# A pair's result fold moved one fill earlier in TensorE's order, in a two-layer cross-attention kernel

## The chip, the core and the metric

The kernel runs on one NeuronCore of a Trainium2 chip. Its engines are TensorE (PE in the profile: matrix products out of SBUF into PSUM; PEld is its weight loads), VectorE (DVE), ScalarE (ACT), GpSimd (POOL) and SyncE (SP, which issues transfers). Each engine works through its own instructions in order, and engines wait for each other on semaphores. The metric is the device time of one execution in microseconds (us).

## The reference

Two cross-attention layers are applied one behind the other to x (4 batches, 256 positions, 160 columns) with a context of 1601 tokens of 256 columns. Each layer has 20 heads of 8 columns. Cut to what matters here:

```python
def layer_0(x, ctx):                       # layer 1 has the same frame
    q, k, v = heads(x @ w_q), heads(text @ w_k), heads(text @ w_v)
    probs = softmax(q @ k.T / sqrt(8))     # 256 x 1593 for each batch and head
    out_text = merge_heads(probs @ v)
    out_ip = merge_heads(masked_attention_over_8_extra_tokens(q, ip))
    return (out_text + out_ip) @ w_out + b_out + x
```

Layer 1 needs more of its text probabilities: `probs @ ctx` for every head, whose length decides a part of the extra tokens' scores. That makes layer 1 by far the longer one.

## The kernel before

After a first part (projections, splitting of keys and queries into bf16 parts, about the first 217 us), the function `attend` goes through 80 pairs of heads: 4 batches of 10 pairs in layer 0 (pairs 0 to 39), then the same in layer 1 (pairs 40 to 79). TensorE's order is written out by hand as a loop over steps s. A step has 15 fills, p = 0 to 14, and each fill is one use of a PSUM buffer of two banks. There are three such buffers, `ps_x`, `ps_y` and `ps_t`, taken in turn, so a fill can start only when the fill three places before it has been read out.

- Fills p = 0, 2, 4, 6, 8, 10, 12 are exponent fills (`exponents`, L1088): scores of pair s, keys by queries, two tiles of 128 tokens for both heads (the fill p = 10 has one tile). ScalarE reads each out with one exponential (L1240) into the fp32 buffer `whole`.
- The other fills are maxima fills (`scores`, L1051): scores of a later pair, queries by keys, out of which VectorE takes running maxima (L1374). The fill three behind an exponent fill is a maxima fill, and the other way round.
- In front of fill 10 `turn_max` (L1062) turns the next pair's maxima into rows in the part of that fill's buffer which the fill leaves free. ScalarE waits for fill 10 and copies the rows into the query buffer in two casts (L1283). Then it reads fills 10 and 12.
- Behind the odd fills 1 to 13 stand the value products of the pair before (`products`, L1105): for each token tile a product of 9 columns per head, fp32, in one of four column strips of the one bank `ps_v`, all summed there. At the next step's start ScalarE copies that bank into `acc` (L1276).
- The fold (`turn_result`, L1073) takes `acc` of two pairs ago as weights, 128 by 128, and a constant matrix `fold` as the 18 moving columns: it sums the strips and turns the result. It is two products, shown in the trace as four matrix instructions, into the bank `ps_n`, which only the fold uses in layer 0. ScalarE copies the sum out (`result_out`, L1252) behind its exponential of fill 6.

A fold belongs to steps 2 to 41. In step 41 it stands at p = 1, in all others at p = 6. The waits in front of it are for `acc` (copied at the step's start) and for the copy of the fold before. In the steps 11 to 17, 21 to 27 and 31 to 37 one stage of a batch's output projection stands behind fill 14. Step 40 is the first of layer 1, and still has the last value products of layer 0.

Of the kernel before, what the change touches and what calls it, by code (L numbers as in the profile page):

```python
# [41 lines left out]
G = B * PAIRS  # L42
# [157 lines left out]
def stage_at(s):  # L200

    j = s % PAIRS - STAGE0
    b = s // PAIRS - 1
    return (b, STAGES[j]) if 0 <= b < B and 0 <= j < len(STAGES) else None
# [24 lines left out]
def at_least(eng, semaphore, value):  # L229

    if value > 0:
        eng.wait_ge(semaphore, value)
# [678 lines left out]
def attend(nc, K, LS, KS, QS, VS, ps_x, ps_y, ps_t, ps_v, ps_n):  # L911


    with ExitStack() as st:
# [55 lines left out]
        with nc.Block() as block:  # L970
# [47 lines left out]
            def _(pe):  # L1018
# [16 lines left out]
                def scores(s, p):  # L1035

                    d, c = max_chunk(MAX_AT[p])
                    pair = s + d
                    if not at_step(pair):
                        return  # L1040
                    n = pair % RING
                    h, e = c // 4, c % 4
                    if c == 0:
                        pe.wait_ge(kq_loaded[n], pair_loads(pair))
                    if c == 3 and G <= pair < G + RING:
                        pe.wait_ge(ones_set, pair - G + 1)
                    wait_free("max", pair, c)
                    a, z = e * QUARTER, min((e + 1) * QUARTER, TXT[layer_of(pair)])
                    for i in range(2):
                        rows = slice(HALF * i, HALF * i + KROWS)  # L1050
                        last = pe.matmul(bank("max", pair, c)[:, i, 0:z - a], qb[rows, n, h * P:(h + 1) * P], kb[rows, n, a:z], start=True, stop=True)  # L1051
                    last.then_inc(chunk_made, 1)

                def turn_max(s):

                    if not at_step(s + 1):
                        return
                    pe.wait_ge(m_parts, s + 2)
                    wait_free("exp" if at_step(s) else "turn", s, TURN_AT)
                    for hh in range(4):  # L1060
                        i, h = hh // NH, hh % NH
                        last = pe.matmul(maxima_bank(s, i)[:, h * P:(h + 1) * P], mp[:, (s + 1) % 2, hh, :], K["identb"][:],  # L1062
                                         start=True, stop=True)
                    last.then_inc(m_turned, 1)

                def turn_result(s):

                    if not 0 <= s - 2 < G:
                        return
                    pe.wait_ge(acc_out, s - 1)  # L1070
                    at_least(pe, turned_out, s - 2)
                    for h in range(NH):
                        last = pe.matmul(ps_n[:, 32 * h:32 * h + 2 * W0], acc[:, s % 2, h * P:(h + 1) * P], K["fold"][:],  # L1073
                                         start=True, stop=True)
                    last.then_inc(turned, 1)

                def exponents(s, p):

                    if not at_step(s):
                        return  # L1080
                    n, e = s % RING, EXP_AT[p]
                    if p == 0:
                        pe.wait_ge(m_rows, s + 1)
                    wait_free("exp", s, e)
                    for a, t in enumerate(GROUPS[e]):
                        for i in range(2):
                            rows = slice(HALF * i, HALF * i + KROWS)
                            last = pe.matmul(bank("exp", s, e)[:, i, a * S:(a + 1) * S], kb[rows, n, t * P:(t + 1) * P], qb[rows, n, :],  # L1088
                                             start=True, stop=True)
                    last.then_inc(st_made, 1)  # L1090

                def products(s, tiles):

                    if not 0 <= s - 1 < G:
                        return
                    n = (s - 1) % 2
                    if tiles[0] == 0:
                        pe.wait_ge(ready, 1)
                        at_least(pe, acc_out, s - 1)
                        pe.wait_ge(v0_loaded[n], 16 * ((s - 1) // 2 + 1))  # L1100
                        pe.wait_ge(exp_done, NE * s)
                    for i in range(2):
                        for t in tiles:
                            r0 = 32 * (2 * i + t % 2)
                            last = pe.matmul(ps_v[r0:r0 + W0, 0:S], vb0[:, n, t, i, :], pe32[:, n, t, i * S:(i + 1) * S],  # L1105
                                             start=(t < 2), stop=(t >= NT - 2))
                    if tiles[-1] == NT - 1:
                        last.then_inc(acc_made, 1)

                def unit(s, q):  # L1110


                    j, n = s - 1 - G, (s - 1) % 2
                    hh, t = q // NT, q % NT
                    if t == 0:
                        at_least(pe, norm_out, 4 * j + hh - 1)
                        if j == 0 and hh == 0:
                            pe.wait_ge(acc_out, G)
                        if j == 0 and hh == 1:
                            pe.wait_ge(turned_out, G)  # L1120
                        if hh % NH == 0:
                            pe.wait_ge(v_right if hh else v_left, j + 1)
                    if hh == 0:
                        pe.wait_ge(low_done, NE * j + GROUP_OF[t] + 1)
                    b, c0 = batch_of(s - 1), WINDOW[hh // NH]
                    hi, lo = ph[n][:, t, hh * P:(hh + 1) * P], pl[n][:, t, hh * P:(hh + 1) * P]
                    eh, el = K["eh"][:, b, t, c0:c0 + W1 + C], K["el"][:, b, t, c0:c0 + W1 + C]
                    ps = (ps_v, ps_n)[hh % 2][:, 0:W1 + C]
                    pe.matmul(ps, hi, eh, start=(t == 0), stop=False)  # L1129
                    if t < NT - 1:  # L1130
                        pe.matmul(ps, hi, el, start=False, stop=False)  # L1131
                        last = pe.matmul(ps, lo, eh, start=False, stop=False)  # L1132
                    else:
                        last = pe.matmul(ps, lo, el, start=False, stop=True)
                    if t == NT - 1:
                        last.then_inc(norm_made, 1)
# [45 lines left out]
                for s in range(-2, 2 * G + 1):  # L1182
                    for p in range(FILLS):
                        if p == 10:
                            turn_max(s)
                        if p in EXP_AT:
                            exponents(s, p)
                        else:
                            scores(s, p)
                        if p == (1 if s == G + 1 else 6):  # L1190
                            turn_result(s)
                        if p in PRODUCTS_AFTER:
                            products(s, PRODUCTS_AFTER[p])
                        if p in UNITS_AFTER and 0 <= s - 1 - G < G:
                            for q in range(*UNITS_AFTER[p]):
                                unit(s, q)
                    if stage_at(s):
                        stage(*stage_at(s))
# [513 lines left out]
```

## Time and profile before

| what | value |
|---|---|
| three runs | 1537.09, 1537.2 and 1539.86 us, median 1537.2 |
| the profiled execution | 1539.36 us, of which 1537.6 us from the first to the last instruction |
| granted clock of TensorE, mean | 0.971 of full speed |
| PE busy | 1463.5 us, 95% of the span |
| DVE busy | 1122.0 us, 73% |
| ACT busy | 1069.2 us, 70% |

Layer 0's pairs lie between about 217 and 635 us, layer 1's behind them. The page's totals mix these stretches. What an edit in layer 0 does is read from a timeline of a single step of it: each row is a run of like instructions on one engine, with its start, its length, and in brackets how long the engine had been idle and which instruction ended that. A modelled length on PE reaches past the start of the next row, because matrix instructions are pipelined, so the spacing of starts is the time to work with.

### The profile page before, as it was taken

What the parts mean: (1) busy time and instruction counts of PE and PEld (TensorE: products, weight loads), DVE (VectorE), ACT (ScalarE), POOL (GpSimd) and SP (SyncE); (2) the same over time, 40 slices, a digit from 0 to 9 for tenths busy, and PEclk for the clock granted to TensorE, in tenths of its full rate; (3) what the DMA queues carried; (4) which work ended last, traced back from release to release, by engine and by line L of the source; (5) the groups of instructions that cost most, each with busy time, mean ns of one, the idle gap of its engine ahead of it and who ended that gap; (6) DMA issues with size and microseconds to landing.
All of it is one profiled execution on the core that took longest, in us unless ns stands there. A gap on an engine that the chain in (4) does not pass through costs nothing. (4 is left out here: it accounts for less than half of the span.)

```text
span 1537.6 us, 32818 instructions
## 1 busy us (share of the span) xinstructions
PE 1463.5 (95%) x12886; PEld 912.5 (59%) x12886; DVE 1122.0 (73%) x1602; ACT 1069.2 (70%) x1974; POOL 189.1 (12%) x363
## 2 busy tenths in 40 slices
PE   7888969999999999999999999999999999999998
PEld 4455523333333333477777777777777777777776
DVE  5777778887787877876767777777767777777742
ACT  2445548877877877876767778777777777787762
POOL 4563300000101101100001000000000000000000
PEclk9899869999999999899999999999999999999997
DMA  5156851111221211110010111000100011001000
GB/s 154 59 170 184 231 119 51 51 51 42 56 55 44 65 45 47 47 26 22 18 26 23 30 26 27 23 19 24 27 23 21 22 26 26 21 20 26 7 1 18
DMA packets 82839, 75.91 MB, mean 49 GB/s; under 512 B 28544, under 2 KB 70900, under 8 KB 82692
## 3 DMA queue, kind: packets, MB, share of 16 engines
q1 hardware_dynamic: 82692, 73.87, 18.1%
q8 instruction: 101, 1.65, 0.4%
q14 instruction: 46, 0.38, 0.1%
HBM read 47.73 MB, written 26.09 MB: 48 GB/s over the span
## 5 line engine op out<-in xcount | busy, mean ns | idle before, releaser
L1389 DVE TENSOR_TENSOR whole<-late,whole 128x1024 f16<-128x1024 f32 (+1 forms) x280 | 319.9, 1142 | 101.6 <-ACT whole L1243 98.4
L1129 PE MATMUL ps_v<-eh,whole 128*128 128x269 f16 x1040 | 292.5, 281 | 0.0
L1374 DVE TENSOR_REDUCE mx<-ps_y 128x2 f32<-128x800 f32 (+2 forms) x227 | 223.7, 986 | 93.3 <-PE ps_y L1051 92.9
L1129 PE MATMUL ps_n<-eh,whole 128*128 128x269 f16 x1040 | 291.4, 280 | 0.0
L1243 ACT CAST whole<-late 128x1024 f16<-128x1024 f32 (+1 forms) x280 | 275.6, 984 | 8.9
L1132 PE MATMUL ps_v<-eh,whole 128*128 128x269 f16 x960 | 268.7, 280 | 0.0
L1131 PE MATMUL ps_v<-el,whole 128*128 128x269 f16 x960 | 268.6, 280 | 0.0
L1132 PE MATMUL ps_n<-eh,whole 128*128 128x269 f16 x960 | 268.1, 279 | 0.0
L1131 PE MATMUL ps_n<-el,whole 128*128 128x269 f16 x960 | 267.9, 279 | 0.0
L1374 DVE TENSOR_REDUCE mx<-ps_x 128x2 f32<-128x800 f32 (+2 forms) x198 | 195.3, 986 | 79.2 <-PE ps_x L1051 79.0
L1374 DVE TENSOR_REDUCE mx<-ps_t 128x2 f32<-128x800 f32 (+2 forms) x215 | 211.3, 983 | 32.2 <-PE ps_t L1051 31.9
L1310 POOL TENSOR_TENSOR mn<-mm,shift 128x4 f32<-128x4 f32 x80 | 51.4, 643 | 1083.5 <-DVE mm L1378 1083.5
L1105 PE MATMUL ps_v<-whole,vb 128*9 128x256 f32 x2080 | 175.4, 386 | 3.2 <-issue 1.6
L1240 ACT ACTIVATE late<-ps_x 128x1024 f32<-128x1024 f32 (+1 forms) x113 | 114.1, 1010 | 87.0 <-PE ps_x L1088 85.2
L1129 PEld LDWEIGHTS ps_v<-eh,whole 128*128 128x128 f16 x1040 | 101.6, 98 | 45.7 <-issue 21.8
L1129 PEld LDWEIGHTS ps_n<-eh,whole 128*128 128x128 f16 x1040 | 101.5, 98 | 38.1 <-issue 20.9
L1240 ACT ACTIVATE whole<-ps_t 128x1024 f32<-128x1024 f32 (+1 forms) x100 | 97.9, 979 | 21.3 <-PE ps_t L1088 19.8
L1132 PEld LDWEIGHTS ps_v<-eh,whole 128*128 128x128 f16 x960 | 94.1, 98 | 17.8
L1240 ACT ACTIVATE whole<-ps_y 128x1024 f32<-128x1024 f32 (+1 forms) x90 | 87.8, 975 | 24.3 <-PE ps_y L1088 23.2
L1132 PEld LDWEIGHTS ps_n<-eh,whole 128*128 128x128 f16 x960 | 93.8, 98 | 17.6
L1131 PEld LDWEIGHTS ps_n<-el,whole 128*128 128x128 f16 x960 | 93.9, 98 | 16.0
L1131 PEld LDWEIGHTS ps_v<-el,whole 128*128 128x128 f16 x960 | 94.2, 98 | 15.4
(435 smaller groups left out, 2093.1 us busy)
## 6 DMA issues: line engine op xcount, KB each, us to landing
e<-in_ctx SPq DMA_DIRECT2D x4, 1536.0 KB
kb<-k_parts SPq DMA_DIRECT2D x80, 74.9 KB
kb<-k_parts SPq DMA_DIRECT2D x80, 74.7 KB
k_parts<-kp SPq DMA_DIRECT2D x12, 400.0 KB
vb<-v_cols SPq DMA_DIRECT2D x40, 117.0 KB, 2.1
v_cols<-late SPq DMA_DIRECT2D x4, 1040.0 KB, 11.4
late<-v_cols SPq DMA_DIRECT2D x40, 104.0 KB, 2.0
qb<-q_parts SPq DMA_DIRECT2D x160, 25.0 KB
```

The costliest lines, as they stand in the source:

```text
L1105: last = pe.matmul(ps_v[r0:r0 + W0, 0:S], vb0[:, n, t, i, :], pe32[:, n, t, i * S:(i + 1) * S], start=(t < 2), stop=(t >= NT - 2))
L1129: pe.matmul(ps, hi, eh, start=(t == 0), stop=False)
L1131: pe.matmul(ps, hi, el, start=False, stop=False)
L1132: last = pe.matmul(ps, lo, eh, start=False, stop=False)
L1240: nc.scalar.activation(dst.rearrange("p t (i q) -> p t i q", i=2), src, ACT.Exp, scale=SCALE).then_inc(exp_done, 1)
L1243: nc.scalar.copy(ph[n][:, t0:t0 + w, :], dst).then_inc(half_done, 1)
L1310: nc.gpsimd.tensor_tensor(mn[:, n], mm[:, n], m_shift, ALU.add).then_inc(m2, 1)
L1374: nc.vector.tensor_reduce(mx[:, pair % 2, c, :], bank("max", pair, c)[:, :, 0:w], AX.X, ALU.max).then_inc(chunk_max, 1)
L1389: nc.vector.tensor_tensor(pl[s % 2][:, t0:t0 + w, :], ring[:, turn % EXPS, 0:w], ph[s % 2][:, t0:t0 + w, :], ALU.subtract).then_inc(low_do ...
```

## The change

In the step's loop the call of `turn_result` now stands behind the products instead of in front of them, and at p = 5 instead of p = 6. In steps 2 to 40 the fold so comes directly behind the value products of fill 5, ahead of the exponent fill 6, where it was behind that fill. In step 41 it stays at p = 1, where no products are. Nothing else changes: the same instructions on each engine, and the same order on all engines but TensorE.

```diff
-                        if p == (1 if s == G + 1 else 6):
-                            turn_result(s)
                         if p in PRODUCTS_AFTER:
                             products(s, PRODUCTS_AFTER[p])
+                        if p == (1 if s == G + 1 else 5):
+                            turn_result(s)
                         if p in UNITS_AFTER and 0 <= s - 1 - G < G:
```

TensorE's order in the middle of a step of layer 0 before the change, from fill 5 to fill 10 (L1051 is a maxima fill, L1105 products, L1088 an exponent fill, L1073 the fold, L1062 the turned maxima):

```order
L1051 MATMUL ps_y<-kb,qb 128x393 x2
L1105 MATMUL ps_v<-whole,vb 9x256 x4
L1088 MATMUL ps_t<-qb,kb 128x256 x4
L1073 MATMUL ps_n<-fold,acc 128x18 x2
L1051 MATMUL ps_x<-kb,qb 128x400 x2
L1105 MATMUL ps_v<-whole,vb 9x256 x4
L1088 MATMUL ps_y<-qb,kb 128x256 x4
L1051 MATMUL ps_t<-kb,qb 128x400 x2
L1105 MATMUL ps_v<-whole,vb 9x256 x4
L1062 MATMUL ps_x<-identb,mp 2x128 x4
L1088 MATMUL ps_x<-qb,kb 128x256 x2
```

Fill 6 is the first L1088 here, in `ps_t`, and fill 9, the L1051 in `ps_t`, is the one that waits for its reading. The same place on TensorE after the change, from fill 5 to fill 8:

```order
L1051 MATMUL ps_y<-kb,qb 128x393 x2
L1105 MATMUL ps_v<-whole,vb 9x256 x4
L1073 MATMUL ps_n<-fold,acc 128x18 x2
L1088 MATMUL ps_t<-qb,kb 128x256 x4
L1051 MATMUL ps_x<-kb,qb 128x400 x2
L1105 MATMUL ps_v<-whole,vb 9x256 x4
L1088 MATMUL ps_y<-qb,kb 128x256 x4
```

Fill 6 and the fold have changed places, and fill 7 now follows fill 6 directly; this piece stands 39 times in the program, once for each of the steps 2 to 40, with the buffers' names rotated in some.

## Rows read from the trace of the kernel before

**Rows 1.** The page: span, and PE's busy time, share and instructions.

```profile
span 1537.6 us, 32818 instructions
PE 1463.5 (95%) x12886; PEld 912.5 (59%) x12886; DVE 1122.0 (73%) x1602; ACT 1069.2 (70%) x1974; POOL 189.1 (12%) x363
```

**Rows 2.** Busy time by engine, granted clock, DMA share: steps 3 to 10.

```profile
246.69:321.01 74.32, 71.51 (x818) 25.04 (x818) 62.18 (x73) 62.43 (x89) 4.42 (x24) 1.00 0.20 53
```

**Rows 3.** PE's timeline from fill 5 to fill 13 of step 6.

```profile
276.89 0.34 PE L1051 MATMUL ps_y<-kb,qb 50*128 50x393 bf16 x2
277.16 0.62 PE L1105 MATMUL ps_v<-whole,vb 128*9 128x256 f32 x8
277.71 0.39 PE L1088 MATMUL ps_t<-qb,kb 50*128 50x256 bf16 x4
278.04 0.62 PE L1073 MATMUL ps_n<-fold,acc 128*128 128x18 f32 x4
278.59 0.34 PE L1051 MATMUL ps_x<-kb,qb 50*128 50x400 bf16 x2
278.86 0.62 PE L1105 MATMUL ps_v<-whole,vb 128*9 128x256 f32 x8
279.41 0.39 PE L1088 MATMUL ps_y<-qb,kb 50*128 50x256 bf16 x4
279.64 0.33 PE L1051 MATMUL ps_t<-kb,qb 50*128 50x400 bf16 x2
279.90 0.62 PE L1105 MATMUL ps_v<-whole,vb 128*9 128x256 f32 x8
280.34 0.29 PE L1062 MATMUL ps_x<-identb,mp 128*2 128x128 bf16 x4
280.56 0.28 PE L1088 MATMUL ps_x<-qb,kb 50*128 50x256 bf16 x2
...
282.35 0.34 PE L1051 MATMUL ps_x<-kb,qb 50*128 50x393 bf16 x2 [0.21 <-ACT whole L1240]
```

**Rows 4.** ACT's timeline in the same step: fills 2, 6, 8, 10.

```profile
275.81 1.02 ACT L1240 ACTIVATE whole<-ps_y 128x1024 f32<-128x1024 f32 x1 [0.23 <-PE ps_y L1088]
...
278.15 1.02 ACT L1240 ACTIVATE whole<-ps_t 128x1024 f32<-128x1024 f32 x1 [0.23 <-PE ps_t L1088]
279.07 0.18 ACT L1252 COPY res<-ps_n 128x36 f32<-128x36 f32 x1
279.85 1.02 ACT L1240 ACTIVATE whole<-ps_y 128x1024 f32<-128x1024 f32 x1 [0.60 <-PE ps_y L1088]
280.94 0.73 ACT L1283 CAST qb<-ps_x 2x256 bf16<-2x256 f32 x2
281.70 0.60 ACT L1240 ACTIVATE whole<-ps_x 128x512 f32<-128x512 f32 x1
```

**Rows 5.** All folds: count, least, median and greatest duration in ns.

```profile
L1073 PE MATMUL ps_n<-fold,acc x160: 264/264/398, 240.9 to 636.7; 128*128 128x18 f32 x160
```

**Rows 6.** PE's timeline in the first part: 64-column, then 128-column fp32 weights.

```profile
57.58 1.51 PE L418 MATMUL ps_x<-ctxT,wk 128*64 128x400 f32 x8
59.02 0.81 PE L426 MATMUL ps_x<-wv,ctxT 128*128 128x324 f32 x2
```

**Rows 7.** ACT's timeline: fill 8 of step 2, of step 23, of step 39.

```profile
242.69 1.02 ACT L1240 ACTIVATE whole<-ps_y 128x1024 f32<-128x1024 f32 x1 [0.59 <-PE ps_y L1088]
...
450.83 1.02 ACT L1240 ACTIVATE whole<-ps_y 128x1024 f32<-128x1024 f32 x1 [0.60 <-PE ps_y L1088]
...
617.24 1.02 ACT L1240 ACTIVATE whole<-ps_y 128x1024 f32<-128x1024 f32 x1 [0.60 <-PE ps_y L1088]
```

**Rows 8.** Step 40: products of fill 5 and fill 6 on PE, its reading on ACT.

```profile
624.64 0.62 PE L1105 MATMUL ps_v<-whole,vb 128*9 128x256 f32 x8
625.61 0.39 PE L1088 MATMUL ps_t<-qb,kb 50*128 50x256 bf16 x4 [0.34 <-DVE mx L1374]
...
627.30 1.02 ACT L1240 ACTIVATE late<-ps_t 128x1024 f32<-128x1024 f32 x1
```

## The prediction

> **What bounds the kernel now.** I read the page first. PE is busy for 95% of the span [rows 1], which names the engine but, over stages with different limits, not the place. The change touches layer 0 alone, so the second view is the table by stretches for eight of its steps without a projection stage: 74.32 us, or 9.29 us a step, PE busy for 71.51, VectorE and ScalarE for 62 each, at a granted clock of 1.00, TensorE's 2.4 GHz level [rows 2]. Nobody is idle for long there, so a wait that ends late anywhere can set the pace. The third view is one step's timeline on PE and ScalarE, read side by side.
>
> On PE, fill 5 starts at 276.89, just as ScalarE's exponential of fill 2 ends (275.81 + 1.02 = 276.83), so that this reading released it [rows 3, 4]. From there to the scores of fill 10 at 280.56 no row on PE has a bracket: 3.67 us in which it goes from one piece to the next without a wait [rows 3]. ScalarE meanwhile is idle for 0.23 us before fill 6 and 0.60 us before fill 8, both times waiting for PE [rows 4]. At the end of the run the roles turn round. ScalarE's casts of the turned maxima start at 280.94, 0.10 us behind the end of fill 10's scores (280.56 + 0.28 = 280.84); they wait for fill 10 by the program. The reading of fill 10 follows from 281.70 to 282.30, and PE's fill 13 at 282.35 waits for that [rows 3, 4]. So the step's loop is: PE alone from fill 5 to fill 10, then ScalarE's casts and exponential, then fill 13 and, through the buffers, the next step. ScalarE's idle 0.60 us before fill 8 is the same in an early step, in one with a projection stage and in the last of layer 0, the first, middle and last of 38 [rows 7].
>
> **The change, step by step.** It removes and adds no instruction. 40 folds stand in the trace (160 records, four to a fold) [rows 5]; those of steps 2 to 40 move, 38 of them within layer 0.
>
> PE's pieces now, by spacing of starts [rows 3]: products to fill 6 0.55 us (277.16 to 277.71), fill 6 to fold 0.33, fold to fill 7 0.55 (278.04 to 278.59), fill 7 to products 0.27. Between fill 5's products and fill 7 these make 1.43 us. In the new order they are products to fold, fold to fill 6, fill 6 to fill 7. The last has a row of its own: fill 8 to fill 9, 0.23 us (279.41 to 279.64). The first two the trace doesn't show in this pairing, so I bound them. From above: no piece starts before the modelled length of the one in front of it is over, 0.62 us for products and fold alike. From below: the loads of the weights run beneath the piece in front, as from products to turned maxima (279.90 to 280.34, 0.44 us). I take 0.55 for each. For fold to fill 6 the nearest row is fold to fill 7, which has the same tile shape, 50 rows by 128 columns. For products to fold it is the first part's step from fp32 weights of 64 columns to fp32 weights of 128 columns, which starts 0.07 us ahead of the modelled end (57.58 + 1.51 = 59.09 against 59.02) [rows 6], exactly as products to fill 6 do (277.16 + 0.62 = 277.78 against 277.71), whereas products to turned maxima start 0.18 ahead.
>
> So fill 6 starts 0.55 + 0.55 - 0.55 = 0.55 us later, while fill 7 and all behind it could start earlier, at 0.55 + 0.55 + 0.23 = 1.33 behind the products instead of 1.43: 0.10 us a step won on PE.
>
> The loss is in what waits for fill 6. Its reading starts 0.44 us behind its scores (277.71 to 278.15), and ScalarE, idle there already, has nothing to put in: the exponential moves by the full 0.55, from 278.15 to 278.70, and ends at 279.72 instead of 279.17 [rows 4]. Fill 9 takes the buffer of fill 6. A release takes about 0.05 us (282.30 to 282.35), so the buffer was ready at 279.22 and PE came for it at 279.64: room of 0.42 us [rows 3, 4]. The delay of 0.55 overdraws it by 0.13: fill 9 starts at 279.77. Behind it, unchanged in spacing, come products (+0.26), turned maxima (+0.44) and fill 10 (+0.22) at 280.69, and ScalarE's casts start at 281.07 instead of 280.94. The 0.10 us that PE has won lies ahead of this wait and is lost in it. ScalarE's fill 8 begins by then no later than before: PE is ready at 279.41 - 0.10 + 0.44 = 279.75, ScalarE after the fold's copy of 0.18 us at about 279.80, against 279.85. So casts, reading of fill 10, fill 13 and the next step all move by 0.13.
>
> VectorE doesn't hide it: its maxima of fill 9 come later too. Queued on PE behind the waiting fill 9 are the products, the turn and fill 10, which are the loop. The wait in front of the fold costs nothing at either place: its input `acc` is copied at the step's start, and the fold's row has no bracket [rows 3]. The fold's own result isn't urgent, since its copy stays where it was on ScalarE. The steps with a projection stage have that stage behind fill 14, outside the stretch, and the same 0.60 us of idle time before fill 8, so the same sum. No transfer moves.
>
> Step 40 has room: its fill 6 waits for VectorE until 625.61, and ScalarE reads it only at 627.30 [rows 8]. With the fold ahead of it fill 6 starts at about 625.74 (its products at 624.64, + 0.55 + 0.55), still 1.1 us ahead of its reading's need. I cost it at nothing.
>
> Sum: 38 x 0.13 = +4.9 us. The profiled execution took 1539.36 us (span 1537.6 and 1.8 around it), so 1544.3 on its scale. It lay 2.2 us above the median of the three runs, 1537.2; on the median's scale the forecast is 1542.1 us. If ScalarE's end of fill 8 (280.87) rather than fill 10 holds the casts now, fill 10 has up to 0.05 us of room, and the sum is 38 x 0.08 = 3.0. Of the unknown spacings, the lower bounds give a delay of fill 6 of 0.44 + 0.44 - 0.55 = 0.33 us, 0.09 inside the room, so 38 x 0.09 = 3.4 us gained; the upper ones 0.62 + 0.62 - 0.55 = 0.69, 0.27 over it, so 10.3 us lost.
>
> **The rivals.** The first is the other side: PE's saved change of tile shape decides. Where the shape changes, starts come 0.07 us ahead of the modelled end; where it stays, as from fill 8 to fill 9, 0.16 ahead [rows 3]. The new order has one change fewer, and if fill 6 came only 0.33 us late, the buffer of fill 9 would be there 0.09 us earlier than PE needs it now: 38 x 0.09 = 3.4 us faster, 1533.8. It decides from a delay under 0.42. For it: both pieces beside the fold have a row where loads are hidden. Against it: those rows are of unchanged shape, and the fold's weights fill all 128 columns. The Trainium skill's page "TensorEngine Tiling (Array Packing)", under Tiling Modes, Key Properties, says that changing the tiling mode drains the engine. This trace's 0.07 against 0.16 agrees with it. By that rule alone PE would win one drain per step; the row on fill 9's buffer is why I don't count it.
>
> The second is no change: one of the two loads is hidden, the products' one say, so fill 6 is 0.44 + 0.55 - 0.55 = 0.44 us late and the room covers all but 0.02 of it: 38 x 0.02 = 0.8 us, 1538.0. For it: both pieces are fp32 with 128 rows. Against it: rows 6, where both are fp32 with 128 rows as well and only the columns change. [...]
>
> The third is a bigger loss: the pieces don't overlap at all, 1547.5, by the upper bounds above. No row of either piece behaves so.
>
> **How the numbers follow.** Forecast 0.74, faster by the saved change 0.08, no change 0.13, bigger loss 0.05. 0.2% of 1537.2 is 3.1 us, about what a measurement of this kernel can tell from no change. The forecast's own spread, 3.0 to 6 us, lies nearly all above that: slower is 0.71 + 0.05 = 0.76, same 0.13 + 0.03 = 0.16, faster 0.08. The range leaves out the first rival and the end of the third: from 1537.5, below the no-change case, to 1546.5.
>
> **What would show it.** In the new trace, a step without a stage should last 9.42 us instead of 9.29. PE's fill 9 should get a bracket that names ScalarE's exponential of fill 6, about 0.2 us long. ScalarE's idle time before fill 6 should grow from 0.23 to about 0.8 and that before fill 8 shrink from 0.60 to under 0.1. Fill 7 should follow fill 6 by 0.23. I am wrong if products to fold or fold to fill 6 take clearly under 0.5 us, if fill 9 has no wait, or if the casts don't move with fill 10.

## The result

The changed kernel took 1544.85 us (median of 5 runs, 1544.32 to 1546.04), the kernel before 1537.2 us in the same comparison. The ratio is 1.0046, with a 95% interval of 1.0032 to 1.0061: slower by 4.9 to 9.4 us. A second comparison on another occasion (below) gave 1.003, 1.0018 to 1.0043. The forecast was 4.9 us slower, 1542.1 us.

The page of the changed kernel has the same instructions, as [rows 1], in a longer span:

```profile
span 1542.6 us, 32818 instructions
PE 1459.9 (95%) x12886; PEld 912.8 (59%) x12886; DVE 1122.3 (73%) x1602; ACT 1066.9 (69%) x1974; POOL 187.9 (12%) x363
```

PE's share is the same 95% to the digit shown. The page gives the longer span, but not the place of the loss; the stretches do. Busy time by engine as in [rows 2] (the stretch, its length, then busy time and count of PE, PEld, DVE, ACT and POOL, granted clock, DMA share, GB/s), first steps 3 to 10, then the whole of steps 2 to 39, in the changed kernel:

```profile
245.58:321.09 75.51, 70.69 (x818) 24.90 (x818) 62.34 (x73) 61.96 (x89) 4.43 (x24) 1.00 0.20 52
236.15:625.21 389.06, 360.79 (x4010) 134.46 (x4010) 305.45 (x366) 299.38 (x445) 35.70 (x141) 1.00 0.19 51
```

And steps 2 to 39 in the kernel before:

```profile
237.41:621.29 383.88, 364.79 (x4010) 135.00 (x4010) 304.71 (x366) 301.62 (x445) 35.68 (x141) 1.00 0.20 52
```

Eight steps last 75.51 us instead of 74.32: 9.44 a step against 9.29. The 38 steps of layer 0 last 389.06 instead of 383.88, 5.18 us more at the same clock, while PE is busy for 4.0 us less. The step's timeline on PE, from fill 5 to fill 13 of step 6, answers to [rows 3]:

```profile
276.23 0.34 PE L1051 MATMUL ps_y<-kb,qb 50*128 50x393 bf16 x2
276.50 0.62 PE L1105 MATMUL ps_v<-whole,vb 128*9 128x256 f32 x8
277.05 0.62 PE L1073 MATMUL ps_n<-fold,acc 128*128 128x18 f32 x4
277.60 0.39 PE L1088 MATMUL ps_t<-qb,kb 50*128 50x256 bf16 x4
277.83 0.33 PE L1051 MATMUL ps_x<-kb,qb 50*128 50x400 bf16 x2
278.09 0.62 PE L1105 MATMUL ps_v<-whole,vb 128*9 128x256 f32 x8
278.64 0.39 PE L1088 MATMUL ps_y<-qb,kb 50*128 50x256 bf16 x4
279.11 0.34 PE L1051 MATMUL ps_t<-kb,qb 50*128 50x400 bf16 x2
279.39 0.62 PE L1105 MATMUL ps_v<-whole,vb 128*9 128x256 f32 x8
279.82 0.29 PE L1062 MATMUL ps_x<-identb,mp 128*2 128x128 bf16 x4
280.04 0.28 PE L1088 MATMUL ps_x<-qb,kb 50*128 50x256 bf16 x2
...
281.84 0.34 PE L1051 MATMUL ps_x<-kb,qb 50*128 50x393 bf16 x2 [0.46 <-ACT whole L1240]
```

Products to fold take 0.55 us, fold to fill 6 0.55, fill 6 to fill 7 0.23. Fill 9 follows fill 8 by 0.47 us, where it was 0.23. There is no bracket at fill 9 in this view, since PE's row counts from the modelled end of fill 8 (278.64 + 0.39 = 279.03). The view of waits of the weight loads, over the same eight steps, names the releaser (columns: who waited, for what, us in total, times, longest):

```profile
PEld ps_t L1051 <- ACT whole L1240: 2.8, 8, 0.4
```

Eight times in eight steps the load for a maxima fill in `ps_t` waited for a reading by ScalarE; in the step above it is the load of fill 9, at 279.11, and the kernel before has no such wait. That reading on ScalarE's timeline, as [rows 4]:

```profile
278.03 1.02 ACT L1240 ACTIVATE whole<-ps_t 128x1024 f32<-128x1024 f32 x1 [0.78 <-PE ps_t L1088]
278.95 0.18 ACT L1252 COPY res<-ps_n 128x36 f32<-128x36 f32 x1
279.08 1.02 ACT L1240 ACTIVATE whole<-ps_y 128x1024 f32<-128x1024 f32 x1
280.42 0.74 ACT L1283 CAST qb<-ps_x 2x256 bf16<-2x256 f32 x2 [0.32 <-PE ps_x L1088]
281.18 0.60 ACT L1240 ACTIVATE whole<-ps_x 128x512 f32<-128x512 f32 x1
```

The reading of fill 6 ends at 278.03 + 1.02 = 279.05 and fill 9 starts at 279.11. ScalarE's idle time has moved from before fill 8 (0.60) to before fill 6 (0.78) and before the casts (0.32), and the casts start 0.10 us behind the end of fill 10's scores (280.04 + 0.28 = 280.32), as before.

### The profile page after: what moved, and what is told of

It is laid out like the page before. It is cut to its first block and busy times, and to the rows that moved or that the text cites. A ratio compares the mean times of both kernels' runs of the same rounds, so it can differ in the third digit from the quotient of the medians.

```text
span 1542.6 us, 32818 instructions
## 1 busy us (share of the span) xinstructions
PE 1459.9 (95%) x12886; PEld 912.8 (59%) x12886; DVE 1122.3 (73%) x1602; ACT 1066.9 (69%) x1974; POOL 187.9 (12%) x363
## 5 line engine op out<-in xcount | busy, mean ns | idle before, releaser
L1105 PE MATMUL ps_v<-whole,vb 128*9 128x256 f32 x2080 | 175.0, 385 | 3.2 <-issue 1.6
```

## The experiments

The best measure is the length of a step without a projection stage, from one reading of fill 0 on ScalarE to the next, since steps repeat to about 0.01 us. The table gives that of step 4; the means over steps 3 to 10 lie within 0.005 of it. The whole run carries scatter from elsewhere. Steps 42 to 78, nearly all of layer 1, last 813.85 or 813.86 us in every profile below. But the first part lasts 212.5 to 217.7 us, step 41, at the turn of the layers, 23.6 to 27.1, and what follows the start of step 79 60.4 to 64.8. So a run's total says little about a single step's 0.1 us.

| kernel | step 4, us | steps 2 to 39, us | run, us | ratio to before, 95% interval |
|---|---|---|---|---|
| before | 9.289 | 383.88 | 1537.2 | |
| changed | 9.434 | 389.07 | 1544.85 | 1.0046 (1.0032 to 1.0061) |
| changed again | 9.435 | 389.04 | 1543.1 | 1.003 (1.0018 to 1.0043) |
| fold ahead of fill 5's products | 9.436 | 389.06 | 1542.87 | 1.0024 (1.001 to 1.0038) |
| fold ahead of fill 8 | 9.320 | 387.14 | 1540.97 | 1.0013 (1.0004 to 1.0023) |
| changed, half reading of fill 6 | 9.186 | 381.64 | 1535.12 | 0.9981 (0.9969 to 0.9992) |
| before, half reading of fill 6 | 9.290 | 385.56 | 1536.87, one run | |
| changed, half a fold | 9.215 | 380.55 | 1533.94, one run | |
| before, half a fold | 9.069 | 375.26 | 1527.72, one run | |
| fold behind fill 10 | 9.166 | 378.66 | 1531.23 | 0.9946 (0.9929 to 0.9963) |
| fold behind fill 12 | 9.020 | 376.14 | 1528.69 | 0.9943 (0.9927 to 0.9958) |

The ratios of the changed kernel again and of the fold behind fill 12 are to a median of 1538.9 us of the kernel before, that of the changed kernel to 1537.2, the other four to 1538.51.

**The fold ahead of the products of fill 5.** Two theories of the loss: the buffer (ScalarE reads fill 6 late, and fill 9 waits) and the pairing (a fold directly behind products costs TensorE time). The edit is against the kernel before.

```diff
-                        if p == (1 if s == G + 1 else 6):
+                        if p == (1 if s == G + 1 else 5):
                             turn_result(s)
                         if p in PRODUCTS_AFTER:
                             products(s, PRODUCTS_AFTER[p])
```

> The fold stands directly behind fill 5, ahead of its value products, in steps 2 to 40; nothing else differs from the kernel before. The buffer theory (the loss is ScalarE's late reading of fill 6, for whose buffer fill 9 waits): fill 6 is as late as in the changed kernel, 0.27 + 0.55 + 0.55 us behind fill 5's start plus 0.55 less the old 0.82, so 0.55 late; fill 9 waits about 0.2 us; a step without a stage lasts 9.43 to 9.45 us and the run 1544 to 1545 us, as the changed kernel. The pairing theory (a fold directly behind value products costs TensorE time, whoever reads fill 6): the pairing is gone, so the loss is gone, 9.2 to 9.3 us a step and 1534 to 1538 us.

PE's timeline, from the fold to fill 9:

```profile
275.95 0.62 PE L1073 MATMUL ps_n<-fold,acc 128*128 128x18 f32 x4
276.50 0.62 PE L1105 MATMUL ps_v<-whole,vb 128*9 128x256 f32 x8
277.05 0.39 PE L1088 MATMUL ps_t<-qb,kb 50*128 50x256 bf16 x4
...
278.09 0.39 PE L1088 MATMUL ps_y<-qb,kb 50*128 50x256 bf16 x4
278.56 0.34 PE L1051 MATMUL ps_t<-kb,qb 50*128 50x400 bf16 x2
```

9.436 us a step, like the changed kernel to 0.002, with fill 9 again 0.47 behind fill 8. The pairing is gone and the loss is not. The run as a whole came out 1.1 us below the 1544 expected, within the scatter.

**The fold ahead of fill 8.** The same neighbours by kind as in the change, two fills later; the edit is against the changed kernel.

```diff
                         if p in PRODUCTS_AFTER:
                             products(s, PRODUCTS_AFTER[p])
-                        if p == (1 if s == G + 1 else 5):
+                        if p == (1 if s == G + 1 else 7):
                             turn_result(s)
```

> The fold stands directly behind the value products of fill 7, ahead of exponent fill 8, with the same neighbours by kind as in the changed kernel. The buffer theory: fill 6 is on time, so fill 9's buffer is free; fill 7 at 277.97 on the old step's clock (held by the reading of fill 4), products 278.24, fold 278.79, fill 8 279.34, fill 9 279.57 instead of 279.64: 0.07 us a step gained, 9.22 us a step, 38 x 0.07 = 2.7 us faster than before, about 1534.5. The pairing theory: as slow as the changed kernel, 9.43 to 9.45 us a step, 1544 to 1545 us.

PE's timeline, fills 6 to 9:

```profile
273.10 0.39 PE L1088 MATMUL ps_t<-qb,kb 50*128 50x256 bf16 x4
273.45 0.34 PE L1051 MATMUL ps_x<-kb,qb 50*128 50x400 bf16 x2
...
274.27 0.62 PE L1073 MATMUL ps_n<-fold,acc 128*128 128x18 f32 x4
274.82 0.39 PE L1088 MATMUL ps_y<-qb,kb 50*128 50x256 bf16 x4
275.05 0.33 PE L1051 MATMUL ps_t<-kb,qb 50*128 50x400 bf16 x2
```

and ScalarE's reading of fill 4:

```profile
272.28 1.02 ACT L1240 ACTIVATE whole<-ps_x 128x1024 f32<-128x1024 f32 x1
```

9.32 us: in a step without a stage nearly the whole loss is gone, against the pairing theory, and fill 9 follows fill 8 by 0.23 without a wait. But the gain of 0.07 that I expected did not come. Fill 7 now waits for the reading of fill 4, which ends at 273.30, and starts at 273.45, 0.15 behind it, not the 0.05 that I took. In the old order the fold lay over that wait. In other steps it is worse: step 38 went from 9.11 to 9.35, since fill 7, without the fold ahead of it, waits there for the reading of fill 4 until 0.56 us behind fill 6. Over steps 2 to 39 this order still loses 3.26 us, so it speaks against the pairing theory by its steps without a stage alone.

**The changed kernel with half a reading of fill 6.**

```diff
+                    heads = dst.rearrange("p t (i q) -> p t i q", i=2)
+                    if e == 3 and not layer:
+                        heads, src = heads[:, :, 0:1, :], src[:, :, 0:1, :]
-                    nc.scalar.activation(dst.rearrange("p t (i q) -> p t i q", i=2), src, ACT.Exp, scale=SCALE).then_inc(exp_done, 1)
+                    nc.scalar.activation(heads, src, ACT.Exp, scale=SCALE).then_inc(exp_done, 1)
...
```

Not printed: GpSimd sets the places that are left out to zero once, and the first value products of each step get one more wait, for these zeros.

> The changed kernel, but ScalarE reads only the first head's half of fill 6 in layer 0 (512 of 1024 columns; the exponentials of the second head's tiles 6 and 7 are left out, zeros stand in their place), which shortens that reading from 1.02 to 0.60 us. The buffer theory: fill 9's buffer is free 0.42 us earlier than in the changed kernel and TensorE reaches it first; fill 9 has no wait, and what is left of the change is its saved change of tile shape: 9.19 to 9.22 us a step, 3 us faster than before, about 1534. The pairing theory: a shorter reading changes nothing on TensorE, 9.43 to 9.45 us a step, 1544 to 1545 us.

Fill 8 and fill 9 on PE (the line numbers are one higher for an added line):

```profile
277.81 0.39 PE L1089 MATMUL ps_y<-qb,kb 50*128 50x256 bf16 x4
278.04 0.33 PE L1052 MATMUL ps_t<-kb,qb 50*128 50x400 bf16 x2
```

and the readings of fill 0 in this step and the next on ScalarE:

```profile
273.06 1.02 ACT L1245 ACTIVATE whole<-ps_t 128x1024 f32<-128x1024 f32 x1 [0.20 <-PE ps_t L1089]
282.25 1.02 ACT L1245 ACTIVATE whole<-ps_t 128x1024 f32<-128x1024 f32 x1 [0.20 <-PE ps_t L1089]
```

9.186 us, and 0.23 from fill 8 to fill 9. With the reading 0.42 us shorter and TensorE's order untouched, the loss of 0.145 turns into a gain of 0.10 over the kernel before, the saved change of tile shape. That is the most direct proof of the buffer theory here, if the half reading does nothing by itself:

**The old order with the same half reading.** The edit is the same, on the kernel before.

> The kernel before, but ScalarE reads only the first head's half of fill 6 in layer 0 (the exponentials of the second head's tiles 6 and 7 are left out, zeros stand in their place). The buffer theory: in this order the buffer of fill 6 has 0.42 us of room already, so the shorter reading moves nothing: 9.29 us a step without a stage. A rival by which the half reading is faster by itself, since ScalarE's work is a bound: 9.19 us or less, as in the changed order with the half reading.

The readings of fill 0 of two steps in a row on ScalarE:

```profile
269.82 1.02 ACT L1245 ACTIVATE whole<-ps_t 128x1024 f32<-128x1024 f32 x1 [0.20 <-PE ps_t L1089]
279.11 1.02 ACT L1245 ACTIVATE whole<-ps_t 128x1024 f32<-128x1024 f32 x1 [0.20 <-PE ps_t L1089]
```

9.290 us against 9.289. The half reading is worth nothing where the buffer has room. Steps with some of the stages, and those right behind the stages, were 0.10 to 0.14 us longer here than before (step 12: 11.28 against 11.17). The traces show where: in step 12 the first value products, which have the added wait, start 0.56 us behind fill 1 instead of 0.46. In steps with no stage in them or just ahead they start as before, so the comparison of step 4 stands; the totals of steps 2 to 39 of both half readings are longer by it.

**Half a fold in either order.** Does the loss depend on the fold's length?

```diff
-                    for h in range(NH):
+                    for h in range(1):
                         last = pe.matmul(ps_n[:, 32 * h:32 * h + 2 * W0], acc[:, s % 2, h * P:(h + 1) * P], K["fold"][:],
...
```

Not printed: VectorE sets `ps_n` to ones once, and an existing wait in front of the first value products covers that too.

> The changed kernel with half a fold: only the first 128 queries' product (two of the four matrix instructions; the second half of the sum is left out, ones stand in its place), 0.22 us shorter. In the changed order the path from fill 5 to fill 9 runs through ScalarE's reading of fill 6, and the fold lies on it whole: 9.434 - 0.22 = 9.21 us a step without a stage. The simple theory that fill 9's room of 0.42 covers a delay of 0.33, so that nothing but the saved change of tile shape is left: 9.19 in that case, and no bracket at fill 9. Both are told apart by fill 9's wait: the first says it still waits for ScalarE, about 0.2 us behind fill 8's start plus 0.23.

> The kernel before with half a fold (the second 128 queries' product left out, ones in its place), 0.22 us shorter on TensorE. In the old order the fold lies on the path from fill 5 to fill 10 whole as well: 9.29 - 0.22 = 9.07 us a step without a stage. Then the order costs the same 0.14 us with half a fold as with a whole one (9.215 against 9.07), and its price is the difference of two paths between fill 6 and fill 9, not the fold's length. The simple theory by which the fold's delay of fill 6 overdraws a fixed room says that half a fold in the new order costs nothing against half a fold in the old: 9.2 to 9.3 us here too.

In the new order fill 8 and fill 9 on PE:

```profile
276.64 0.39 PE L1088 MATMUL ps_y<-qb,kb 50*128 50x256 bf16 x4
277.11 0.34 PE L1051 MATMUL ps_t<-kb,qb 50*128 50x400 bf16 x2
```

and in the old order the readings of fill 0 of two steps in a row on ScalarE:

```profile
270.86 1.02 ACT L1240 ACTIVATE whole<-ps_t 128x1024 f32<-128x1024 f32 x1 [0.20 <-PE ps_t L1088]
279.93 1.02 ACT L1240 ACTIVATE whole<-ps_t 128x1024 f32<-128x1024 f32 x1 [0.20 <-PE ps_t L1088]
```

9.215 us in the new order, still 0.47 from fill 8 to fill 9, and 9.069 in the old: both as worked out from the path. The order costs 0.146 us with half a fold and 0.145 with a whole one (by the means over steps 3 to 10, 0.144 and 0.149). So the loss isn't a part of the fold that sticks out of a fixed room.

**The changed kernel again.** Nothing is edited.

> The changed kernel once more, beside the kernel before on the same chip. Within layer 0 the profiled pair of executions differed by 5.2 us (38 steps), the medians of the first comparison by 7.6. If the steps are the whole of the loss, the ratio here is 1.0034 with an interval that holds it, about 5 us, and the profile's steps 2 to 39 are again 389.0 to 389.2 us long against 383.9. If something outside these steps is part of it (the turn of the layers, layer 1), the ratio stays near 1.0046 and that part of the profile is longer than before by 2 us or more.

Steps 2 to 39 last 389.04 us, and the ratio is 1.003, 4.6 us, which holds the steps' 5.2 in its interval. In the first pair of profiles the span differed by 5.0: 1.3 us less up to step 2, 5.2 more in steps 2 to 39, about 0.9 more in step 41 and 0.1 behind it. Step 41 has the same instructions in the three kernels whose rows follow, in the columns of [rows 2]: the kernel before, the changed one and the one with the fold behind fill 10 (below).

```profile
635.56:661.58 26.02, 25.74 (x212) 18.38 (x212) 19.38 (x30) 16.81 (x35) 1.46 (x3) 0.90 0.10 27
639.48:666.43 26.95, 26.66 (x212) 18.80 (x212) 19.39 (x31) 16.81 (x35) 1.46 (x3) 0.87 0.10 26
629.80:653.42 23.62, 23.30 (x212) 17.16 (x210) 19.04 (x30) 16.72 (x34) 1.47 (x3) 1.00 0.11 30
```

The step is the longer, the lower its mean granted clock (0.90, 0.87, 1.00): in the first two TensorE is at 0.50, its 1.2 GHz level, until 640.5 and 646.4 us. So the 0.9 us go with the clock. The three profiles with the whole loss have 0.87 there and the others 0.88 to 1.00; whether the order in layer 0 has a part in how long the clock stays down is not shown. What makes up the first ratio's surplus over 5.2 us, in runs without a profile, stays open.

**The fold where ScalarE holds TensorE up.** In the old order fill 13 waits for ScalarE [rows 3], so the fold might be hidden ahead of it. ScalarE's copy has to move along. The edit is against the changed kernel.

```diff
-                        if p == (1 if s == G + 1 else 5):
+                        if p == (1 if s == G + 1 else 10):
...
-                        if e == (1 if s == G + 1 else 3):
+                        if e == (1 if s == G + 1 else 5):
                             result_out(s)
```

> The fold stands behind fill 10, in the stretch in which ScalarE casts the turned maxima and reads fill 10, and ScalarE's copy of the fold stands behind that reading. The buffer theory, carried on to where TensorE has room: TensorE reaches fill 9 after 279.00 but waits for the reading of fill 6 until 279.23, fill 10 comes at 280.15 instead of 280.56, the casts at 280.53 instead of 280.94, fill 13 at 281.96 instead of 282.35, fold hidden: 0.37 us a step gained, about 8.92 us a step, 38 x 0.37 = 14 us faster than before, about 1523. A rival by which TensorE's total time is the bound: only a change of tile shape differs from before, 9.2 to 9.3 us a step, 1534 to 1538 us.

Faster by 7 us in the medians, but 9.17 us a step, not 8.92. Fill 7 on PE, and the reading of fill 12 on ScalarE:

```profile
276.81 0.35 PE L1051 MATMUL ps_x<-kb,qb 50*128 50x400 bf16 x2 [0.17 <-ACT whole L1240]
```
```profile
280.81 1.02 ACT L1240 ACTIVATE whole<-ps_t 128x1024 f32<-128x1024 f32 x1 [0.20 <-PE ps_t L1088]
```

Two waits that I had not followed stand against the gain: fill 7 comes up against the reading of fill 4 again, and fill 12, behind the fold, keeps ScalarE waiting. In the trace the loop now runs from fill 7 on PE through the fold to fill 12, over its reading to the next step's fill 0, and over the readings of fills 0 and 4 to the next fill 7: the fold lies on it whole. The next kernel moves the fold behind fill 12 (12 for 10 and 6 for 5 in the same lines).

> The fold stands behind fill 12, ahead of fill 13, and ScalarE's copy of it behind the reading of fill 12. With the fold behind fill 10 a step took 9.17 us: there fill 12 came only after the fold, ScalarE waited 0.20 us for it, and the next step's fill 0 waited for that reading. The buffer theory: fill 12 comes 0.55 us earlier than there, its reading follows that of fill 10 without a gap, fill 0 comes 0.29 earlier and fill 7 of the next step 0.23 earlier: 8.9 to 8.95 us a step, 38 x 0.36 = 13.7 us faster than before, about 1524 to 1525. The rival by which TensorE's total time is the bound: no faster than behind fill 10, 9.15 to 9.3 us a step, 1531 to 1538 us.

ScalarE's readings of fills 10 and 12, then VectorE's maxima of fill 13:

```profile
275.05 0.60 ACT L1240 ACTIVATE whole<-ps_x 128x512 f32<-128x512 f32 x1
275.55 1.02 ACT L1240 ACTIVATE whole<-ps_t 128x1024 f32<-128x1024 f32 x1
```
```profile
276.21 0.98 DVE L1374 TENSOR_REDUCE mx<-ps_x 128x2 f32<-128x786 f32 x1 [0.70 <-PE ps_x L1051]
```

ScalarE's gap is gone as expected, and a step lasts 9.02 us. That is 0.07 to 0.12 above what I worked out: the fold now stands ahead of fill 13, for whose scores VectorE waits 0.70 us. The wait alone is no proof, since it is 0.69 in the changed kernel; but VectorE's maxima of fills 13 and 14 lead to fill 2 of the next step (see below), so the fold lies on the loop here too. That was read from the trace and not tried. Against the kernel before the run is faster by the ratio 0.9943, some 9 us (6.5 to 11.2), and its steps 2 to 39 are the shortest of the orders tried.

## Why the prediction was right

The loop that the prediction named held, and the trace of the kernel before closes it. The prediction went from fill 13 to the next step "through the buffers" and did not name the engine. It is VectorE, with its maxima of fills 13 and 14; then comes fill 2 of the next step on PE, in the buffer of fill 14:

```profile
282.74 0.97 DVE L1374 TENSOR_REDUCE mx<-ps_x 128x2 f32<-128x786 f32 x1 [0.43 <-PE ps_x L1051]
283.63 0.98 DVE L1374 TENSOR_REDUCE mx<-ps_y 128x2 f32<-128x800 f32 x1
284.67 0.39 PE L1088 MATMUL ps_y<-qb,kb 50*128 50x256 bf16 x4
```

The second of the maxima ends at 283.63 + 0.98 = 284.61, and fill 2 starts at 284.67. Its reading releases fill 5, and the loop is round: 3.67 us from fill 5 to fill 10, 1.79 over the casts and the reading of fill 10 to fill 13, 2.32 over VectorE to fill 2, and 1.51 over its reading to fill 5 make 9.29. In the changed kernel the first part takes 3.81, 0.14 more, and the others together 0.01 more.

- **What bounds.** The loop through PE from fill 5 to fill 10, then ScalarE's casts, held. A PE piece 0.22 us shorter on it shortened a step by 0.22 in both orders (half a fold).
- **The unknown spacings.** Products to fold and fold to fill 6 were taken as 0.55 us each; both measured 0.55. The row of another fp32 pair of unlike shape [rows 6] was the right one to go by.
- **The delay and the wait.** Fill 6's reading begins after 0.78 us of idle time (forecast about 0.8), ScalarE's wait before fill 8 is gone (under 0.1), and fill 9 waits 0.24 us (about 0.2). The changed order and the order without the pairing have the wait and the loss together; the half reading takes both away. The forecast bracket at fill 9 did not come in PE's rows, only in the waits of the weight loads.
- **The room of the casts.** That fill 10 and not ScalarE's fill 8 holds the casts, left open by 0.05 us, is settled: ScalarE now idles 0.32 us before them and they still start 0.10 behind fill 10.
- **The size.** 0.13 us a step was forecast; 0.149 was measured as the mean of steps 3 to 10, 5.2 us over 38 steps instead of 4.9. Fill 9 comes 0.13 later behind fill 5, as forecast (2.88 against 2.75). About 0.01 arises behind it, where the prediction kept all spacings: the products follow fill 9 by 0.28 instead of 0.26. Of the 38 steps 36, with a stage or without, lost 0.14 to 0.15 us; steps 14 and 25 were about 0.2 us longer than their like in the profile of the kernel before. The first comparison's 7.6 us of medians is more than the steps explain, the second one's 4.2 less.
- **The rivals.** The saved change of tile shape is real, 0.10 us a step, but showed only with the reading shortened. No load was hidden, and nothing ran without overlap.
- **A weak place.** The room of 0.42 us is no constant, since PE's way to fill 9 in the old order holds the fold. Half a fold delays fill 6 by 0.33 us, inside 0.42, and still loses 0.146 against half a fold in the old order, where PE comes to fill 9 0.22 earlier and the room is only 0.20. The loss is the difference of two paths from fill 6 to fill 9: over ScalarE 0.44 + 1.02 + 0.05 = 1.51 us, over PE without the fold 0.33 + 0.27 + 0.55 + 0.23 = 1.38 [rows 3, 4].

## What to carry to other kernels

When a piece moves from behind to ahead of an instruction that another engine reads, compare the two paths to the next use of that buffer, the reader's and the issuing engine's: the moved piece lies on both, so its length cancels. An idle bracket on the reading engine shows that a delay there passes on whole, and a saved cost on the busy engine counts only up to the next wait. Before moving a piece into a gap, follow every fill that comes earlier for it, since the wait that it covered comes out, as at fill 7 here.

## What was unexpected of the hardware

A fill that waits for one reading started about 0.05 us behind the reading's end (fill 9 of the changed kernel: 279.05, 279.11). Fill 7, the first maxima fill of a pair, which by the program waits for a reading and for the pair's transfers, started 0.15 behind it (273.30, 273.45). With the fold behind fill 10, fill 0, which by the program has two waits as well, started 0.15 behind the reading of fill 12 (280.81 + 1.02 = 281.83, 281.98). And the one wait that the half reading's edit adds to the first value products came out as 0.10 us in step 12, though what it waits for was long done. But fill 13 has two waits by the program too and started 0.05 behind the reading of fill 10 (282.30, 282.35 [rows 3, 4]), and in step 4 the added wait cost nothing. So the number of waits alone does not explain it, and the cause stays open. The one change of tile shape that the new order saves on TensorE is worth 0.10 us: with fill 6 and fill 7 side by side the half reading gave a step of 9.186, in the old order 9.290.
